# Attention and mixture-of-experts kernel: biases as six rows, another order of the setup, w2 roundings moved

### What is the reference?

```python
n = layernorm(x)                                    # rows of 256
q, k, v = n @ Wq.T + bq, n @ Wk.T + bk, n @ Wv.T + bv
r = softmax(q.k over the row    - dist(w) / (2 sigma^2)) @ v
c = softmax(q.k over the column - dist(h) / (2 sigma^2)) @ v
x = x + (r + c) @ Wo.T + bo
t = layernorm(x)
expert = argmax(t @ wg); gate = softmax(t @ wg)[expert]   # 256 places for each expert
x = x + gate * (relu(t @ w1[expert]) @ w2[expert])        # w1 256 x 1024, w2 1024 x 256
```

### Which lines change?

The three biases of 256 are loaded by GpSimd's queue as six rows of 128 into a scratch tile, turned by one TensorE transpose and copied out of PSUM by VectorE; before, they were loaded as columns, two by SyncE and one by GpSimd. The first x rows are loaded ahead of Wk. Sigma and the wide bo load are issued after the first two reciprocal roots. VectorE normalises the first of the first two x tiles. On TensorE, the first transpose, the bias product and query(0) stand ahead of fold_logits and the Wo transposes, and scores(0) and transpose_x(1) stand ahead of fold_values; Wo is turned in another PSUM bank. ScalarE and VectorE follow in order (ScalarE normalises before it casts A; VectorE builds the masks before the norm of group 2). In the expert loop, expert 1's w2 halves are rounded between its hidden casts in the order second, first, and expert 7's two halves together before the exponentials and squares; GpSimd subtracts in the same orders, and for expert 7 before its reciprocal root.

```diff
@@ -140,7 +140,8 @@
 
         w1_in_sb, w2_in_sb = sb("w1_in_sb", [P, DC, F]), sb("w2_in_sb", [P, FC, D])
         wq_sb, wk_sb, wv_sb, wo_sb = (w2_in_sb[:, DC * n:DC * (n + 1), :] for n in range(4))
-        bq_sb, bv_sb, bo_cols = sb("bq_sb", [P, DC]), sb("bv_sb", [P, DC]), sb("bo_cols", [P, DC])
+        bias_cols = sb("bias_cols", [P, 3 * DC])
+        bq_cols, bv_cols, bo_cols = (bias_cols[:, DC * n:DC * (n + 1)] for n in range(3))
         bv_wide, bo_wide = sb("bv_wide", [P, DC, P]), sb("bo_wide", [P, DC, P])
         ones_wide = sb("ones_wide", [P, P])
         bo_sb = sb("bo_sb", [P, D])
@@ -203,6 +204,7 @@
 
         xn2, onehot, sl_early = [xn, h_high[1][:, 0:2, :]], [y[0], h_high[1][:, 2:4, :]], sl[:, 0:2, :]
         xn2_low = h_low[1][:, 0:2, :]
+        bias_rows_in = pT[0:3 * DC, 0, 0:P]
         place_row = bv_wide[:, :, :].rearrange("p a b -> p (a b)")
         square_g = [[pT[:, 0, :], pT[:, 1, :]], [b[:, :, :].rearrange("p a b -> p (a b)") for b in (e_row, s_row)]]
 
@@ -222,6 +224,7 @@
         ps_s_last = [ps_s[:, 0, :], ps_xT[:, 1, :]]
         ps_pT_last = [ps_pT, ps_q]
 
+        ps_bias = ps_v[:, 0, 0:3 * DC]
         ps_wgsum, ps_qbias, ps_obias, ps_ow = bank_pT[:, 0:E], ps_o[:, 1, MW:MW + DC], ps_o[:, 1, 0:D], ps_o[:, 1, D:VW]
         ps_wo_wgc = ps_o[:, 0, 0:DC * EXTRA].rearrange("p (a b) -> p a b", a=DC)
 
@@ -231,9 +234,10 @@
 
         ps_y_last = [ps_gT[0][:, 0, :], ps_y[1][:, 1, :]]
 
-        const_in, eye_in, weights_in, wv_in, small_in, wg_in, token_in = (sem(n) for n in (
-            "const_in", "eye_in", "weights_in", "wv_in", "small_in", "wg_in", "token_in"))
-        bq_in, rows_in, wo_in = sem("bq_in"), sem("rows_in"), sem("wo_in")
+        const_in, eye_in, weights_in, wv_in, wg_in, token_in = (sem(n) for n in (
+            "const_in", "eye_in", "weights_in", "wv_in", "wg_in", "token_in"))
+        biases_in, rows_in, wo_in = sem("biases_in"), sem("rows_in"), sem("wo_in")
+        biases_turned, bias_cols_ready, xn0_half_ready = sem("biases_turned"), sem("bias_cols_ready"), sem("xn0_half_ready")
 
         x_in = [sem(f"x_in{j}") for j in range(len(X_GROUPS))]
         w1_in, w2_in = sem("w1_in"), [sem(f"w2_in{h}") for h in range(2)]
@@ -341,14 +345,11 @@
                 a, b = X_GROUPS[g]
                 sp.dma_start(x_sb[:, a:b, :], x_view[:, a:b, :]).then_inc(x_in[g], 16)
 
+            load_x(0)
             sp.dma_start(wk_sb, matrix(Wk)).then_inc(weights_in, 16)
-            load_x(0)
             sp.dma_start(ident_sb[:, :], eye).then_inc(eye_in, 16)
             load_x(1)
             sp.dma_start(wv_sb, matrix(Wv)).then_inc(wv_in, 16)
-            with nc.allow_non_contiguous_dma(reason="bias columns of 128"):
-                for columns, b in ((bv_sb, bv), (bo_cols, bo)):
-                    sp.dma_start(columns[:, :], b.rearrange("(c p) -> p c", p=P)).then_inc(small_in, 16)
             load_x(2)
             sp.dma_start(table_in[:, :], tables_in).then_inc(const_in, 16)
             sp.dma_start(w1_in_sb[:, :, :], w1_view[0]).then_inc(w1_in, 16)
@@ -432,10 +433,8 @@
             nc.gpsimd.memset(empty[:, :], 0.0).then_inc(token_ready, 1)
             pool.wait_ge(token_ready, 1)
             nc.gpsimd.memset(empty[:, COL_TOK:COL_TOK + 1], float(NOWHERE)).then_inc(empty_ready, 1)
-            with nc.allow_non_contiguous_dma(reason="bias columns of 128"):
-                nc.gpsimd.dma_start(bq_sb[:, :], bq.rearrange("(c p) -> p c", p=P)).then_inc(bq_in, 16)
-            nc.gpsimd.dma_start(sigma_sb[:, :], sigma[None, :].to_broadcast([P, 1])).then_inc(rows_in, 16)
-            nc.gpsimd.dma_start(bo_sb[:, :], bo[None, :].to_broadcast([P, D])).then_inc(rows_in, 16)
+            for n, b in enumerate((bq, bv, bo)):
+                nc.gpsimd.dma_start(bias_rows_in[DC * n:DC * (n + 1), :], b.rearrange("(c p) -> c p", p=P)).then_inc(biases_in, 16)
 
             def first_rstd(g):
                 a, b = X_GROUPS[g]
@@ -447,10 +446,12 @@
 
             for g in range(2):
                 first_rstd(g)
+            nc.gpsimd.dma_start(sigma_sb[:, :], sigma[None, :].to_broadcast([P, 1])).then_inc(rows_in, 16)
+            nc.gpsimd.dma_start(bo_sb[:, :], bo[None, :].to_broadcast([P, D])).then_inc(rows_in, 16)
 
             pool.wait_ge(ones_ready, 1)
-            pool.wait_ge(small_in, 32)
-            bv_cols_wide, bo_cols_wide = (b[:, :].unsqueeze(2).to_broadcast([P, DC, P]) for b in (bv_sb, bo_cols))
+            pool.wait_ge(bias_cols_ready, 1)
+            bv_cols_wide, bo_cols_wide = (b.unsqueeze(2).to_broadcast([P, DC, P]) for b in (bv_cols, bo_cols))
             nc.gpsimd.tensor_tensor(bv_wide[:, :, :], bv_cols_wide, bv_cols_wide, ALU.add)
             nc.gpsimd.tensor_tensor(bo_wide[:, :, :], bo_cols_wide, ones_wide[:, :].unsqueeze(1).to_broadcast([P, DC, P]),
                                     ALU.mult).then_inc(wide_ready, 1)
@@ -541,8 +542,8 @@
 
             def split_w2(e, parts):
 
-                for h in parts:
-                    pool.wait_ge(w2_high_ready, 2 * e + h + 1)
+                for n, h in enumerate(parts):
+                    pool.wait_ge(w2_high_ready, 2 * e + n + 1)
                     half = w2_half[h]
                     nc.gpsimd.tensor_tensor(w2_low[e % 2][:, half, :], w2_in_sb[:, half, :], w2_high[e % 2][:, half, :].bitcast(f32),
                                             ALU.subtract).then_inc(w2_low_ready[h], 1)
@@ -567,7 +568,7 @@
 
             split_w2(0, [0])
             slot_rstd(0)
-            split_w2(1, range(2))
+            split_w2(1, (1, 0))
 
             for j in range(2):
                 pool.wait_ge(x2_stored[j], 16 * (B // 2 - j))
@@ -575,8 +576,12 @@
             scatter_y(0)
             slot_rstd(1)
             for e in range(1, E - 1):
-                slot_rstd(e + 1)
-                split_w2(e + 1, range(2) if e + 2 < E else [0])
+                if e + 2 < E:
+                    slot_rstd(e + 1)
+                    split_w2(e + 1, range(2))
+                else:
+                    split_w2(e + 1, [0])
+                    slot_rstd(e + 1)
                 scatter_y(e)
             scatter_y(E - 1)
 
@@ -723,31 +728,33 @@
                 step = product(ps_q[:, d, :], wq_sb, wk_sb, chunk[d], whole)
             step.then_inc(fold_a, 1)
 
+            pe.wait_ge(biases_in, 48)
+            pe.wait_ge(eye_in, 16)
+            nc.tensor.transpose(ps_bias, bias_rows_in, ident_sb[0:3 * DC, 0:3 * DC]).then_inc(biases_turned, 1)
             pe.wait_ge(wg_in, 16)
             for c in range(DC):
                 step = nc.tensor.matmul(ps_wgsum, ones_wide[:, :], wg_sb[:, c, :], start=c == 0, stop=c == DC - 1)
             step.then_inc(wgsum_made, 1)
-            pe.wait_ge(bq_in, 16)
+            pe.wait_ge(xn0_half_ready, 1)
+            transpose_x(0)
+            pe.wait_ge(bias_cols_ready, 1)
             for d in range(DC):
-                step = product(ps_qbias[:, d:d + 1], wk_sb, bq_sb[:, :].unsqueeze(2), chunk[d], whole)
+                step = product(ps_qbias[:, d:d + 1], wk_sb, bq_cols.unsqueeze(2), chunk[d], whole)
             step.then_inc(qbias_made, 1)
+            pe.wait_ge(a_ready, 1)
+            query(0)
             pe.wait_ge(wo_in, 16)
             pe.wait_ge(wgc_ready, 1)
             fold_logits()
-            pe.wait_ge(eye_in, 16)
-            transpose_x(0)
             for c in range(DC):
                 for m in range(DC):
-                    step = nc.tensor.transpose(ps_s[:, m, c * P:(c + 1) * P], wo_sb[:, c, m * P:(m + 1) * P], ident)
+                    step = nc.tensor.transpose(ps_pT[:, m, c * P:(c + 1) * P], wo_sb[:, c, m * P:(m + 1) * P], ident)
             step.then_inc(fold_wo, 1)
 
-            pe.wait_ge(a_ready, 1)
-            query(0)
+
+            scores(0)
+            transpose_x(1)
             fold_values()
-
-
-            transpose_x(1)
-            scores(0)
             fold_biases()
             query(1)
             pe.wait_ge(m_ready, 1)
@@ -873,7 +880,7 @@
 
                 act.wait_ge(nmr_ready, x_group(i) + 1)
                 wait(act, xT_made, i)
-                for t in range(2):
+                for t in range(1 if i == 0 else 0, 2):
                     r = 2 * i + t
                     step = nc.scalar.activation(xn[:, t, :], x_sb[:, r, :], ACT.Identity, scale=rstd[:, r:r + 1], bias=nmr[:, r:r + 1])
                 step.then_inc(xn_ready, 1)
@@ -936,16 +943,16 @@
                     act.wait_ge(w2_in[h], 16 * (e + 1))
                     nc.scalar.activation(w2_high[e % 2][:, w2_half[h], :], w2_in_sb[:, w2_half[h], :], ACT.Copy).then_inc(w2_high_ready, 1)
 
+            normalised_x(0)
             act.wait_ge(fold_a, 1)
             nc.scalar.activation(a_high[:, :, :], ps_q, ACT.Copy, scale=-1.0).then_inc(a_high_ready, 1)
-            normalised_x(0)
             transposed_x(0)
-            act.wait_ge(fold_wo, 1)
-            nc.scalar.activation(woT[:, :, 0:D], ps_s, ACT.Copy).then_inc(wo_ready, 1)
```

(25 more changed lines are left out.)

### What did one profiled run look like?

One profiled execution on the slowest core, in us unless ns is written; L12 is line 12 of the kernel. 1 busy time (PEld: TensorE's weight loads), 2 busy tenths in 40 slices (PEclk: granted clock), 3 DMA queues, 4 the chain that ended last, 5 costly groups with the idle time before them and its releaser, 6 DMA issues.

```text
span 188.3 us, 3855 instructions
## 1 busy us (share of the span) xinstructions
PE 174.4 (93%) x1344; PEld 166.8 (89%) x1344; DVE 130.7 (69%) x391; ACT 113.0 (60%) x271; POOL 117.9 (63%) x141
## 2 busy tenths in 40 slices
PE   7999997999999998889999999899999999998780
PEld 7979996999999995689999899799999999997770
DVE  0669999999889787665674846859869598345520
ACT  3359965796794885326538918945938649366000
POOL 5262794488686684773303977898394682947532
PEclk9999999999999999999999999999999999999697
DMA  5999999012212214955990446539586383160010
GB/s 162 222 369 364 289 282 304 11 62 82 90 58 85 88 58 137 287 201 158 344 387 27 120 156 226 190 103 330 166 294 206 117 269 111 55 216 2 21 50 28
DMA packets 23716, 31.67 MB, mean 168 GB/s; under 512 B 2584, under 2 KB 20505, under 8 KB 23696
## 3 DMA queue, kind: packets, MB, share of 16 engines
q1 hardware_dynamic: 20960, 26.38, 43.6%
q0 software_dynamic: 1648, 4.24, 6.7%
q10 hardware_dynamic: 1088, 0.79, 1.3%
HBM read 23.02 MB, written 8.55 MB: 168 GB/s over the span
## 4 chain that ended last, share of the span: by engine, by line
PE 79%; ACT 6%; DVE 6%; POOL 3%; issue 3%; POOLq 1%; ACTq 0%; DVEq 0%
PE banks_v L601 7%; PE banks_o L671 7%; PE banks_v L608 7%; PE banks_v L602 7%; PE bank_q L608 4%; PE bank_pT L601 4%; PE bank_pT L608 4%; PE bank_pT L602 4%; PE bank_q L601 4%; PE bank_q L602 3%; PE bank_s L608 3%; PE bank_s L602 3%; PE bank_s L601 3%; PE bank_xT L608 2%; PE bank_xT L601 2%
## 5 line engine op out<-in xcount | busy, mean ns | idle before, releaser
L547 POOL TENSOR_TENSOR w_low<-w_in_sb,w_high 128x1024 fp32r<-128x1024 f32 x14 | 34.7, 2496 | 9.2 <-ACT w_high L937 9.1
L564 POOL DMA_INDIRECT out<-y,goal x16 | 19.9, 1243 | 8.8 <-issue 5.1
L671 PE MATMUL banks_o<-v_sb,pT 128*128 128x266 f32 x64 | 16.7, 398 | 0.3 <-ACT pT L905 0.3
L491 POOL DMA_INDIRECT slots<-row,slot x14 | 14.1, 1010 | 4.2 <-issue 2.8
L601 PE MATMUL banks_v<-w_high,h_high 128*128 128x256 f32 x64 | 16.0, 287 | 0.8 <-issue 0.8
L1293 DVE TENSOR_TENSOR w_low<-w_in_sb,w_high 128x1024 fp32r<-128x1024 f32 x12 | 15.5, 1294 | 1.4 <-ACT w_high L931 1.4
L937 ACT ACTIVATE w_high<-w_in_sb 128x1024 fp32r<-128x1024 f32 x16 | 16.2, 1049 | 0.0
L602 PE MATMUL banks_v<-w_high,h_low 128*128 128x256 f32 x64 | 15.7, 283 | 0.0
L931 ACT ACTIVATE w_high<-w_in_sb 128x1024 fp32r<-128x1024 f32 x14 | 14.7, 1056 | 0.2 <-DMA w_in_sb<-in_L_ffn_w 0.2
L554 POOL TENSOR_SCALAR var_g<-ss_g 128x2 f32<-128x2 f32 x8 | 2.3, 288 | 19.9 <-ACT pT L1003 13.0
L601 PE MATMUL bank_pT<-w_high,h_high 128*128 128x256 f32 x56 | 14.0, 287 | 0.4 <-issue 0.4
(11 more groups left out here) (246 smaller groups left out, 640.3 us busy)
## 6 DMA issues: line engine op xcount, KB each, us to landing
w_in_sb<-in_L_ffn_w SPq DMA_DIRECT2D x8, 1024.0 KB, 5.2
w_in_sb<-in_L_ffn_w SPq DMA_DIRECT2D x16, 512.0 KB, 3.7
sl<-slots SPq DMA_DIRECT2D x9, 266.0 KB, 6.1
slots<-empty SPq DMA_DIRECT2D x8, 266.0 KB, 8.0
out<-row SPq DMA_DIRECT2D x7, 256.0 KB, 2.5
sl<-in_x SPq DMA_DIRECT2D x4, 256.0 KB, 6.3
sl<-in_x SPq DMA_DIRECT2D x2, 512.0 KB, 9.0
table_in<-in_tables SPq DMA_DIRECT2D x1, 294.0 KB, 7.4
```

Of the source, the lines that this page charges most:

```text
L491: nc.gpsimd.indirect_dma_start(slot_rows, bass.IndirectOffsetOnAxis(ap=slot_of(i)[:, t:t + 1].bitcast(u32), axis=0), row_of(i)[:, t, :], N ...
L547: nc.gpsimd.tensor_tensor(w2_low[e % 2][:, half, :], w2_in_sb[:, half, :], w2_high[e % 2][:, half, :].bitcast(f32), ALU.subtract).then_inc ...
L564: nc.gpsimd.indirect_dma_start(out_rows, bass.IndirectOffsetOnAxis(ap=goal[j][:, c:c + 1].bitcast(u32), axis=0), y[j][:, c, :], None, boun ...
L671: step = nc.tensor.matmul(ps_o[:, t, 0:VW], pT[:, c, t * P:(t + 1) * P], v_sb[i % 2][:, c, 0:VW], start=c == 0, stop=c == 1)
```

### How fast was the old version?

| | before |
|---|---|
| median of 3 runs | 190.58 us (188.62 to 192.19) |
| the profiled execution, its own time | 190.09 us |
| its span in the trace | 188.3 us |
| TensorE busy | 174.4 us (93%) |
| VectorE busy | 130.7 us (69%) |
| ScalarE busy | 113.0 us (60%) |
| GpSimd busy | 117.9 us (63%) |
| TensorE's share of the chain that ended last | 79% |
| mean granted TensorE clock | 0.984 |

### What was predicted before the run?

The prediction took the expert loop to be bound by TensorE, with the setup paying for the gain there: 190.6 - 4.2 (loop) + 3 (setup) = 189.4 us, range 186.0 to 193.0.

### Did it help?

Change in run time: +2.1%.

| | before | after |
|---|---|---|
| median of 10 runs | 190.44 us (188.62 to 192.19) | 194.33 us (192.87 to 195.10) |
| ratio to before, 95% interval | | 1.0213 (1.0177 to 1.0248) |
| the profiled execution, its own time | 190.09 us | 194.62 us |
| its span in the trace | 188.3 us | 192.6 us |
| cast that closes the attention part (xg_high by VectorE) starts | 80.79 us | 90.34 us |

The kernel became 2.1% slower; the interval leaves open whether the loss is over or under 2%. The last two lines of the table, from the two timelines and chains, split the difference: up to the cast 9.55 us are lost, and from there to the last output row 101.98 us became 96.62 us, so 5.36 us are given back.

A forecast was written before the change was run, and what follows sets the result against it.

The forecast's parts named there:

- 4.2 us gained in the expert loop: Expert loop: three TensorE waits go, 3.2 us, and perhaps 1 us more returns from the granted clock; together 4.2 us.
- the term of the setup: Setup: the second xT_low slips from 15.86 us to near 18.8, and about 3 us of delay passes through to TensorE.
- The step that failed: Setup, VectorE: sigma and bo, issued near 12.5 us, let masks that ran from 14.27 us start near 15.7.
- The first query: Setup: the first row pair's rounding shrinks from two activations, 1.09 us, to one; the first query starts about 1 us earlier.
- The order of the setup: Setup: scores(0) and second transpose precede fold_values, ScalarE casts second xT after fold_m; xT_low slips from 15.86 to about 18 us.
- busy without a gap: VectorE, from the second xT_low into the first turns: no gap, so about 3 us of delay passes through to TensorE.
- The three waits of the loop: TensorE at experts 1 and 2, 0.45 and 0.79 us, and before the last, 2.0 us: all expected to go, 3.2 us.
- The clock dip behind the last wait: Last expert: granted clock at 0.6 of full speed; output products take about 7.5 us against 6, perhaps 1 us returns.
- The strongest way to a slower time: Setup: small loads land later, idle TensorE loses its clock, last dip stays; 193.9 us. Slower by over 2%: 0.14.

### Why was the prediction wrong?

The main cause of the measured 2.1% loss is the late issue of two small loads. Sigma and the wide bo load (128 KB) moved behind two groups of reciprocal roots, to 13.0 and 13.65 us; bo landed 7.6 us later, and VectorE, which asks for both before it builds the masks, stood idle for 7.43 us. With only these two issues moved back to the front, the kernel took 187.7 us instead of 194.3 us; with only these two moved late in the old kernel, it took 194.0 us instead of 190.7.

Point by point:

- The forecast was a total of 189.4 us, range 186.0 to 193.0: 4.2 us gained in the expert loop against 3 us lost in the setup. Measured: 194.33 us, with 5.4 us gained against 9.55 us lost. The gain and the loss were sought in the right places, and the term of the setup was too small by a factor of three.
- The step that failed: sigma and bo issued near 12.5 us were taken to be there near 15.7 us, when the masks start, so about 3 us from issue to use. No row stood behind that. The masks started at 21.32 us, 5.6 us later than forecast, and that is most of the 6.6 us that the setup's term lacked. The tile view of the kernel before shows that the same load, issued at 2.83 us, took 6.5 us. Issue near 12.5 us, 0.6 us for sigma's own issue and those 6.5 us would have given 19.6 us for the masks instead of 15.7, 3.9 us more, and with it a forecast of 193.3 us, 1 us short of the measured time. The view of the changed kernel gives a DMA share of 1.12 from 14 to 21.3 us, with 4.75 MB moved between 8 and 22 us; that of the kernel before gives 0.94 from 2.8 to 9.3 us, while the early load was under way. No run issued this load beside idle DMA engines, so that the traffic is what makes it slow is likely and not shown. The Trainium skill, page "DMA: Bandwidth & Descriptors", section "Anatomy of one DMA — SWDGE (gpsimd) path", fits 2.0 us plus bytes over 436e3 for a load issued from GpSimd, an estimate of 2.3 us for this load of 128 KB. The traces disagree: 5.7 to 7.6 us in every kernel here; the measurement decides.
- The first query was said to start about 1 us earlier, because ScalarE normalises one tile instead of two ahead of it. ScalarE's cast of it started 0.56 us earlier (11.98 us instead of 12.54). Right in kind, half in size.
- The order of the setup was said to put the low part of the second row pair (xT_low, for which TensorE's second query waits) near 18 us even without the loads. With the loads early it came at 18.39 us, behind an idle time of 1.42 us for ScalarE's cast, which stands behind that of the folded values. Right. In total the setup's other changes, the bias rows and the order of the loads included, cost 2.6 us up to the end of the attention part. Putting fold_values back ahead moved that point 0.8 us earlier in the trace, 0.55 us of it present before the moved products began, and the timed runs resolve no difference. What then holds it is a second path of nearly the same length: the third norm behind the masks, whose root the first exponential still waited for, 1.9 us late. That was read from the trace; with the loads early, neither the norm nor both together were put back.
- VectorE was said to be busy without a gap, so that its delay passes through. It did, and it grew, from 8.27 us at the second xT_low to 9.6 us at the third. A computation of two columns took 1.83 us instead of 0.26 us at that place before: the GpSimd subtraction of 2.38 us had slid to 27.35 us and lay beside it. The Trainium skill, page "SBUF — State Buffer", section "SBUF: two separate sides", says that the port pair that VectorE and GpSimd share is an exclusive lock held for a whole instruction. The trace agrees: the VectorE operation began at 27.92 us and ended at 29.75 us, and the subtraction at 29.73 us.
- The three waits of the loop, 0.45, 0.79 and 2.0 us, were said to go, and all went.
- The clock dip behind the last wait was put at 1 us. It was 1.5 us: 16 products took 3.66 us at a granted clock of 0.51 (the level of 1.2 GHz), and 2.15 us behind the same wait at full clock, in the old kernel with only the two loads late. So the dip does not follow from the wait alone. What is left of the 5.4 us, 0.7 us, was in no term: the first product after each of the three waits takes 0.36 us at full clock, where without a wait it takes 0.12 us. With the loop's part alone the kernel took 185.2 us, 5.6 us less than before.
- The strongest way to a slower time was said to be later landing together with a lost clock in the setup while the last clock dip stays, at 193.9 us: 6 us lost, 3 regained. The landing was it; the clock was not, and the last dip went. That the number lies 0.4 us from the measured one is luck, since the terms were 9.55 and 5.4 us. TensorE did run 4.9 us at half rate in the setup, but with 26 extra products in its idle time, which kept it at full speed, the kernel took 194.5 us, no faster.

### What carries over to other kernels?

Before a load is moved later, read how long that very load took from issue to landing in the trace, not how small it is, and find the first operation that asks for it: everything behind that operation on its engine waits too. An in-order engine makes a wait dearer by what the program puts behind it, so work that needs nothing new belongs ahead of the wait (here one norm ahead of the masks gave back 1.9 us of the loss). When putting one thing back gains nothing, look for a second path of the same length before calling it harmless. When one change has parts in separate stages, time the parts alone: here the loop's part alone was the fastest kernel, 185.2 us, and the late issue of two loads hid it.

### What did the runs show of the hardware that was not expected?

- A broadcast load of 128 KB from GpSimd's queue took 6.3 to 6.9 us from issue to landing when issued 2.8 to 3.7 us into the kernel, 5.7 us at 12.1 us and 7.3 to 7.6 us at 12.9 to 13.7 us. Sigma, of one element per partition, with 1/256 of the bytes, took 5.2 us at 2.3 us and 7.1 us at 13.0 us.
- The same loss of the clock is worth nothing or everything by place: after a TensorE wait of 2.0 us half rate cost 1.5 us at the end, where TensorE alone was the path; after a wait of 5.7 us in the setup it cost at most 0.3 us, since VectorE and ScalarE were the path.
- The same wait of 2.0 us at the same place of the same program was followed by a granted clock of 0.51 in one execution and of 1.00 in another, whose setup ran some 6 us later.
- VectorE operations of one or two columns, or of 128, took 1.4 to 2.4 us beside a GpSimd subtraction, against 0.15 to 0.35 us otherwise. Where these meet moved with every shift of the setup.
